# Ternary feed-forward: small column operations on other engines, and the down products between the two halves of the up projection

## The diff under test

On DVE, the negated mean and the variance of a pair leave `ffn_moments`, and GpSimd makes them in `ffn_center`. The three scale columns of a pair leave `ffn_scales`, and ScalarE makes them in a new `fscales`, in even steps behind its copy; a column `floor_scale` for them is made once. On TensorE, `ffn_up` is split: gate half, transposition of the hidden rows, down products, up half, then the pair's transposition. Waits are set to match.

```diff
+        floor_scale = sb("floor_scale", [P, 1])
...
             def ffn_center(q):
                 if has(q, PAIRS):
                     b = q % 2
+                    seen(pool, F["moments"], q, 3, 3, PAIRS)
+                    seen_pair("q", q - 2)
+                    pool.tensor_scalar(fvar[:, b, :], fmv[:, b, :, 1], 1.0, EPS, ALU.mult, ALU.add)
+                    pool.tensor_scalar(fminus[:, b, :], fmv[:, b, :, 0], -1.0, 0.0, ALU.mult, ALU.add).then_inc(F["var"], 1)
                     seen_pair("var", q)
-                    seen_pair("q", q - 2)
                     pool.tensor_tensor(frstd[:, b, :], fvar[:, b, :], minus_half[:, 0:2], ALU.pow).then_inc(F["rstd"], 1)
                     seen_pair("rstd", q)
-                    seen_pair("scales", q - 2)
+                    seen(pool, F["chain"], q - 2, 3, 3, PAIRS)
...
             def ffn_quant(q):
-                    seen_pair("scales", q)
+                    seen(pool, F["chain"], q, 3, 3, PAIRS)
...
-            def ffn_up(s):
+            def ffn_half(s, u):
+
                 if has(s):
-                    seen_pair("xT", s // 2)
-                    for n in range(2 * INNER // 512):
-                        if n == 0:
-                            seen(pe, F["silu"], s - 1)
-                        if n == 2:
-                            seen(pe, F["prod"], s - 1)
+                    if u == 0:
+                        seen_pair("xT", s // 2)
+                        seen(pe, F["silu"], s - 1)
+                    else:
+                        seen(pe, F["prod"], s - 1)
+                    for n in (2 * u, 2 * u + 1):
                         for k in range(KD):
                             mm = pe.matmul(PS[:, n], fxT[:, s // 2 % 2, s % 2, k, :], wgu_q[:, k, n * 512:(n + 1) * 512],
                                            start=(k == 0), stop=(k == KD - 1))
-                        if n == 1:
-                            mm.then_inc(F["gate_psum"], 1)
-                    mm.then_inc(F["up_psum"], 1)
+                    mm.then_inc(F["up_psum"] if u else F["gate_psum"], 1)
...
             for s in range(-6, SEQ + 2):
-                ffn_up(s + 1)
+                ffn_half(s + 1, 0)
                 p_turn(s - 1)
+                ffn_down(s - 2)
+                ffn_half(s + 1, 1)
                 if s % 2:
                     q_turn((s - 1) // 2 + 2)
-                ffn_down(s - 2)
...
+            def fscales(q):
+                if has(q, PAIRS):
+                    c = q % 4
+                    seen(act, F["chain"], q, 3, 3, PAIRS)
+                    nc.scalar.mul(fgate[:, c, :], fstep[:, c, :], winv[:, 0:1])
+                    seen(act, F["back"], 2 * q - 7)
+                    nc.scalar.mul(fup[:, c, :], fstep[:, c, :], winv[:, 1:2])
+                    seen(act, F["pinv"], 2 * q - 7)
+                    nc.scalar.mul(ffloor[:, c, :], finv[:, q % 2, :], floor_scale[:, 0:1]).then_inc(F["scales"], 1)
...
                 fp_copy(s - 1)
                 if s % 2:
                     fx_copy((s - 1) // 2 + 2)
+                else:
+                    fscales(s // 2 + 2)
...
+            dve.tensor_scalar(floor_scale[:], wscale[:, 1:2], EPS, None, ALU.mult)
...
             def ffn_moments(q):
+                    seen_pair("var", q - 2)
...
-                    seen(dve, F["moments"], q, 3, 3, PAIRS)
-                    seen_pair("rstd", q - 2)
-                    seen_pair("xn", q - 2)
-                    dve.tensor_scalar(fminus[:, b, :], fmv[:, b, :, 0], -1.0, None, ALU.mult)
-                    dve.tensor_scalar(fvar[:, b, :], fmv[:, b, :, 1], EPS, None, ALU.add).then_inc(F["var"], 1)
...
             def ffn_scales(q):
+                    seen_pair("scales", q - 4)
                     dve.tensor_scalar(fstep[:, c, :], ftop[:, b, :], EPS, 1.0 / 127.0, ALU.max, ALU.mult).then_inc(F["chain"], 1)
                     seen(dve, F["chain"], q, 2, 3)
                     seen_pair("q", q - 2)
+                    seen(dve, F["scales"], q - 2, 1, 1, PAIRS)
                     dve.reciprocal(finv[:, b, :], fstep[:, c, :]).then_inc(F["chain"], 1)
-                    seen(dve, F["silu"], 2 * q - 7)
-                    dve.tensor_scalar(fgate[:, c, :], fstep[:, c, :], winv[:, 0:1], None, ALU.mult)
-                    seen(dve, F["back"], 2 * q - 7)
-                    dve.tensor_scalar(fup[:, c, :], fstep[:, c, :], winv[:, 1:2], None, ALU.mult)
-                    seen(dve, F["chain"], q, 3, 3)
-                    dve.tensor_scalar(ffloor[:, c, :], finv[:, b, :], wscale[:, 1:2], EPS, ALU.mult, ALU.mult).then_inc(F["scales"], 1)
```

## The computation

```python
def _weight_quant(w):
    scale = 1.0 / jnp.clip(jnp.mean(jnp.abs(w)), 1e-05)
    return jnp.clip(jnp.round(w * scale), -1.0, 1.0) / scale
def _act_quant(x):
    scale = 127.0 / jnp.clip(jnp.max(jnp.abs(x), axis=-1, keepdims=True), 1e-05)
    return jnp.clip(jnp.round(x * scale), -128.0, 127.0) / scale
def _bitlinear(x, w):
    return jnp.einsum('bsi,oi->bso', _act_quant(x), _weight_quant(w))
...
x = _layernorm(h)                       # 256 wide
gate = silu(_bitlinear(x, w_gate))      # 1024 wide
up = _bitlinear(x, w_up)
h = h + _bitlinear(gate * up, w_down)
```

## Baseline

| what | value |
|---|---|
| time, median of 3 runs (range) | 1328.84 us (1327.9 to 1329.53) |
| profiled execution, time / span | 1328.43 / 1326.5 us |
| mean granted TensorE clock, whole run / 1220 to 1260 us | 0.97 / 1.00 |
| busy from 1220 to 1260 us: PE, DVE, ACT, POOL | 31.06, 37.51, 20.14, 22.22 us of 40 |
| from one residual add of an odd step to the next (1222.34 to 1232.31 us) | 9.97 us for two tiles |

### Its profile

How to read it: one execution, slowest core, us unless ns; L and a number is a source line. 1 busy time by engine, 2 the same in 40 slices (tenths; PEclk the granted TensorE clock), 3 DMA queues, 4 the chain that set the end, 5 groups by cost and what they waited for, 6 DMA issues and landing times.

```text
span 1326.5 us, 26122 instructions
## 1 busy us (share of the span) xinstructions
PE 1192.9 (90%) x9810; PEld 880.4 (66%) x9810; DVE 854.9 (64%) x1609; ACT 652.6 (49%) x1186; POOL 415.2 (31%) x539
## 2 busy tenths in 40 slices
PE   7999968999998889998999999489999999677776
PEld 4566637777776478885666666378888888445454
DVE  1532117899996664453333333389999998599996
ACT  2222228889885223222333333167777777455454
POOL 1110022332330247700000000656665653155553
PEclk9899979999999989999999999689999999999999
DMA  7332144446650122201222222201011100000001
GB/s 255 106 134 89 72 163 146 137 128 202 208 160 2 48 100 104 100 1 48 87 88 88 88 88 76 68 25 34 25 34 33 34 26 1 1 13 28 28 25 36
DMA packets 64329, 103.86 MB, mean 78 GB/s; under 512 B 9104, under 2 KB 47680, under 8 KB 63696
## 3 DMA queue, kind: packets, MB, share of 16 engines
q1 hardware_dynamic: 50800, 58.14, 13.3%
q0 software_dynamic: 13408, 44.05, 10.5%
HBM read 60.22 MB, written 41.94 MB: 77 GB/s over the span
## 4 chain that ended last, share of the span: by engine, by line
PE 74%; DVE 10%; ACT 6%; issue 5%; POOL 2%; DMA 1%; SPq 1%; POOLq 0%; DVEq 0%; ACTq 0%
PE banks L973 9%; PE banks L802 7%; PE banks L983 5%; PE banks L810 5%; PE banks L760 4%; PE banks L844 4%; PE banks L831 4%; PE banks L634 4%; PE banks L625 3%; PE banks L819 2%; DVE fp L1732 2%; PE banks L657 2%; PE banks L908 2%; PE banks L906 2%; PE banks L907 2%
## 5 line engine op out<-in xcount | busy, mean ns | idle before, releaser
L1430 DVE TENSOR_REDUCE rmax<-banks 128x16 f32<-128x2048 f32 x64 | 146.6, 2291 | 57.6 <-PE banks L760 57.5
L503 POOL DMA_INDIRECT yrow<-placed_y,place x64 | 63.7, 995 | 289.6 <-DMA placed_y<-ey 273.7
L802 PE MATMUL banks<-ident,prob 128*128 128x128 f32 x1024 | 140.0, 280 | 15.3 <-ACT prob L1110 11.7
L1110 ACT COPY prob<-banks 128x512 f32<-128x512 f32 x256 | 138.0, 591 | 19.7 <-PE banks L802 19.2
L1437 DVE TENSOR_TENSOR prob<-banks,rmax 128x2048 f32<-128x2048 f32 x64 | 146.4, 2287 | 1.1
L973 PE MATMUL banks<-w_sb,exT 128*128 x288 | 137.3, 600 | 0.6 <-ACT exT L1232 0.6
L802 PEld LDWEIGHTS banks<-ident,prob 128*128 128x128 f32 x1024 | 112.9, 142 | 29.3 <-ACT prob L1110 18.8
L1137 ACT ACTIVATE prob<-prob 128x2048 f32<-128x2048 f32 x64 | 122.7, 1918 | 18.9 <-DVE prob L1437 18.9
L1667 DVE SCALAR_TENSOR_TENSOR eact<-etanh,banks 128x256 f32<-128x256 f32 x72 | 30.3, 421 | 135.2 <-ACT etanh L1244 135.2
L1025 PE MATMUL banks<-wgu_q,fxT 128*128 128x512 bf16 x256 | 67.7, 390 | 34.7 <-DVE fp L1732 33.4
L983 PEld LDWEIGHTS banks<-w_sb,ehT 128*128 128x128 f32 x288 | 54.6, 190 | 38.8 <-issue 35.0
(11 more groups left out here) (216 smaller groups left out, 2726.7 us busy)
## 6 DMA issues: line engine op xcount, KB each, us to landing
placed_x<-zeros SPq DMA_DIRECT2D x8, 1152.0 KB
ex<-placed_x SPq DMA_DIRECT2D x72, 128.0 KB, 2.1
placed_y<-ey SPq DMA_DIRECT2D x72, 128.0 KB, 1.7
qkv_table<-trec SPq DMA_DIRECT2D x16, 512.0 KB, 2.6
w_sb<-in_w SPq DMA_DIRECT2D x10, 512.0 KB, 4.4
wst<-in_w_gu POOLq DMA_DIRECT2D x4, 1024.0 KB, 6.1
out<-resid SPq DMA_DIRECT2D x32, 128.0 KB, 1.7
w_sb<-in_w SPq DMA_DIRECT2D x10, 256.0 KB, 4.8
```

What stands on the lines that cost most here:

```text
L503: pool.indirect_dma_start(yrow[:, b, c, :], None, placed_y, bass.IndirectOffsetOnAxis(ap=place[:, s, c:c + 1].bitcast(U32), axis=0))\
L802: mm = pe.transpose(PS[:, 4 + r % 2, c * P:(c + 1) * P], prob[:, b, 4 * r + c, :], ident[:])
L1110: nc.scalar.copy(prob[:, b, 4 * r:4 * r + 4, :].rearrange("p a n -> p (a n)"), PS[:, 4 + r % 2, :]).then_inc(a["pT"], 1)
L1430: dve.tensor_reduce(rmax[:], sc, AX.X, ALU.max).then_inc(a["rmax"], 1)
```

## Timing with the edit

New time over old: 0.9849, so faster.

The changed kernel takes 1308.32 us (median of 4, 1307.75 to 1309.53) against 1328.77 us before (median of 4, 1327.9 to 1329.53): a ratio of 0.9849, 95% interval 0.9834 to 0.9864, or 20.5 us less.

The account below looks back on a forecast made before the run. VectorE (DVE) was taken to set the pace in the steady last stage. Steady pairs 11.5 us plus last steps 4.5 us, start even, made 16 us less: 1313 us, range 1307 to 1320.

Parts of the forecast that it names:

- Main cause: Steady part of the last stage: VectorE sets the pace, so DVE time taken away there comes out of the end.
- The last steps: End of the stage: each add waits 1.18 us for down products; new order takes about 0.9 us from five steps, 4.5 us.
- The steady pairs: Last stage: 1.08 us of 9.97 removed, 0.2 back as a wait; net 0.88 us in about 13 pairs, 11.5 us.
- The odd step: Steady pair, step with the moments: add starts at about 1221.65 instead of 1222.34, with columns moved and down products earlier; 0.71 us.
- The even step: Steady pair, step with the scales: three scale columns leave DVE between 1227.01 and the add at 1227.38; 0.37 us.
- a new wait of 0.2: Before DVE's maximum of the centred rows: a wait of 0 to 0.4 us appears because centring ends later; taken as 0.2.
- GpSimd's two columns: Before the centring: two more columns, about 0.34 us each, move the centring's end from 1224.12 to about 1224.9.
- The start of the stage: Start of the last stage: counted as even, no gain or loss.
- The way to a slower end: ScalarE's queue: multiplications await late scales, holding Silu and gate half back 0.5 us a tile beyond the gain; about 1334 us; 0.04.

## Looking back

### Why the prediction was right, with one term too small

The forecast was 1313 us in a range of 1307 to 1320; the time is 1308.3, against 1328.8 before.

**Main cause, foreseen.** VectorE, which works through its instructions in order, sets the pace of the ternary stage. Two tiles took 9.97 us on it before and 8.74 after, and twelve such pairs make 14.8 of the 18.8 us by which the profiled spans differ. The two parts of the change need each other in the odd steps (those with the moments). With TensorE's new order alone such a step went from 4.93 to 4.52 us and the kernel to 1318.98 us; with the moved columns alone the step stayed at 4.93 us, because the residual add then waited 0.75 us instead of 0.31 for down products queued behind the up half and two transpositions, and the kernel took 1325.84 us; with both the step is 4.08 us. In a pair of tiles the order alone gives 0.42 us and the columns alone 0.38, but both together 1.23. The medians' two gains alone, 9.7 and 2.9 us, add up to 12.6; together they give 20.5. Not all of that last difference lies in the pairs: with the moved columns alone the profiled execution lost 3.1 us at the two ends of the stage. The forecast had argued that the two parts need each other, saying that the add waits for the down products as well as for the columns.

**The last steps, foreseen.** Five steps at 0.9 us, 4.5 us, were expected from the add that no longer waits for its down products; the last seven steps took 4.2 us less. The order alone gives all of it: 26.28 us before, 22.13 with the order alone, 22.11 with both. That the sum came so close is partly luck. Four adds and not five lost a wait, the waits were longer than 0.9 us (1.61 and three times 1.18, 5.15 in all), and 0.9 us came back as waits of three products for TensorE.

**The steady pairs, too small.** The step that missed is the term "net 0.88 us in each of about 13 steady pairs: 11.5 us". A pair gave 1.23 us, and twelve of them 14.8 us. Two things were mis-sized.
- The odd step was put at 0.71 us and gave 0.85. The add was taken to start where the negated mean had started, at 1221.63, but without any column between it starts closer behind the moments: 0.22 us after the start of their two last operations (`fmv`), where the column had started 0.34 after it.
- The even step, which has the scales of a pair, was put at 0.37 us less a new wait of 0.2, and gave 0.38. The new wait is there, 0.12 us ahead of the maximum of the centred rows (`ftop`), which starts 0.20 us after the reciprocal of the hidden scale (`fpinv`) instead of 0.08. It costs nothing, because the small operation behind that maximum, the pair's step column (`fstep`), can't end before GpSimd's quantisation of the hidden rows does: it ends 1.40 us after `fpinv` starts in both kernels. With the negated mean and the variance back on VectorE that wait was gone and the even step still 4.66 us. With GpSimd's quantisation of the hidden rows halved in width, the step column fell from 0.48 to 0.19 us and the even step to 4.24.

**The rest.** GpSimd's two columns were put at about 0.34 us each by its 128x1 operation. They take 0.19 each, but what counts is how much later the centring starts behind that operation, and that is 0.67 us (1.78 instead of 1.11), the 0.68 of the forecast. The start of the stage was counted as even: the first product comes 1.0 us later (1165.14 us instead of 1164.13), since ScalarE's table load now stands behind the second pair's scales. From the stage's first moments to that product it is 11.53 us before and 12.48 after, and 11.45 with the three scale columns put back on VectorE. By the fourth tile 0.1 us of the delay is left.

**The way to a slower end** was that ScalarE's three multiplications hold Silu and the gate half back. Its 1334 us doesn't follow from its own 0.5 us a tile, which over the 26 tiles of 13 pairs would make 13 us, about 1342. The multiplications take 0.28 to 0.30 us each, and from 1180 to 1300 us no product waited for Silu. With those columns back on VectorE the kernel took 1316.48 us, 8.2 us more.

### What to carry to other kernels

Where one in-order engine sets the pace, look at what its instruction would wait for next once the work ahead of it is gone; where such a wait stands right behind, as in the odd steps here, the move pays only if that wait goes too, and the two have to be changed together and timed apart. Read a small operation's duration against what GpSimd does at that moment: the 0.62 us of a step column were mostly a wait that the profile shows as busy time, and it shrank here when GpSimd's work was shortened. A wait that ends before such a stretched operation could end anyway is free.

### What the runs showed of the hardware

VectorE's operation on two columns in SBUF (`tensor_scalar`, 128x2) takes 0.17 us in the stage's first pairs, where GpSimd's quantisation of the hidden rows isn't running yet. In all the steady pairs of the kernel before, the negated mean takes 0.33 or 0.34 us and the step column (`fstep`) 0.62, and both end 0.01 to 0.03 us after that quantisation ends, whenever that is. In the program neither operation waits for a semaphore of that quantisation. Halving GpSimd's operation brought the step column from 0.48 us in the changed kernel to 0.19, and its end is again 0.01 to 0.03 us behind GpSimd's. So VectorE stood still until GpSimd had finished, and the profile counts that as busy time. The Trainium skill, SBUF — State Buffer, section Who interferes with whom, says that a `tensor_scalar` can enter a mode that takes the pair of ports shared with GpSimd, and that whoever issues first keeps it for the whole instruction while the other stops; the ends of these rows agree. The same section says that `tensor_reduce` never contends on this chip, and by that rule the maximum of the centred rows should not care: it takes 0.67 us with the quantisation beside it, in the kernel before and with the negated mean and the variance put back on VectorE, and 0.69 in the first pairs of the kernel before, without it, which agrees.
